# Cross-attention: operand stacks filled by DMA instead of by selection matmuls, maxima and exponentials of a head pair in one instruction

### Which function is being tuned?

```python
Q = (query @ Wq.T + bq).reshape(B, Sq, 16, 16).transpose(0, 2, 1, 3)
K = (key_value @ Wk.T + bk)...   # same shape; V likewise
scores = jnp.einsum('bhqd,bhkd->bhqk', Q, K) / np.sqrt(16)
attn = jax.nn.softmax(scores, axis=-1)
context = jnp.einsum('bhqk,bhkd->bhqd', attn, V)
output = context.transpose(0, 2, 1, 3).reshape(B, Sq, 256) @ W_o.T + b_o
x = output + query
return (x - mu) / jnp.sqrt(var + 1e-5) * ln_gamma + ln_beta
```

### What was edited?

Q and K are projected with the features reordered, so that the rows of each half of the partitions belong to one head of each pair. ScalarE writes their high parts from PSUM, VectorE the low parts, also from PSUM. Six DMA transfers per batch (16 partitions, 4 pairs, Q and K, 512 elements: 256 KB each) copy the parts into the stacks. The parts have one buffer; the stacks have four. The ones in the stack are set once. The maxima are turned before they are negated and split. Maxima and exponentials of a pair are one instruction each on 1024 elements; the maxima have one pair of banks. The slot order is new, the projections run two batches ahead, the output two slots later; the loop body has four slots in place of two.

```diff
+            def fill_stack(b, r4):
+
+                wait(sp, exp_done, PAIRS * (b - 3))
+                sp.wait_ge(qk_lo_done, KT * (b + 1))
+                for place in range(3):
+                    for side in range(2):
+                        row = HALF * side + DK * place
+                        sp.dma_start(
+                            stack[r4][row:row + DK].rearrange("p l a m s -> p l a (m s)").bitcast(F32),
+                            qk_parts[HALF * side:HALF * (side + 1), PLACES[place]].rearrange("p i m s -> p i (m s)").bitcast(F32),
+                        ).then_inc(stack_in[r4 % 2], 16)
...
+            def max_rows(b, r4, m):
+                sp.wait_ge(neg_lo_done, KT * b + m + 1)
+                for part in range(2):
+                    row = PARTS + part
+                    sp.dma_start(stack[r4][row:row + HALF + 1:HALF, :, 0, m, :].bitcast(F32),
+                                 neg_max[m][part][:, :].bitcast(F32)).then_inc(max_rows_in[m], 16)
...
+            def slot(n, r4):
+                if live(n - 1):
+                    max_rows(n - 1, (r4 - 1) % RING, 1)
+                if live(n + 1):
+                    fill_stack(n + 1, (r4 + 1) % RING)
+                if live(n + 4) and not (isinstance(n, int) and n + 4 < 2):
+                    load_xc(n + 4, r4 % 2)
...
-                elif what == "stack":
-                    pair = use[5]
-                    m, f, j = pair // MP, pair // 2 % 2, pair % 2
-                    pe.wait_ge(qk_lo_done, 4 * b + 2 * m + f + 1)
-                    bank_read(n, k)
-                    for a in range(2):
-                        mm = nc.tensor.matmul(ps[:, a * S:(a + 1) * S], sel[:, f, a, j, :], qk_parts[m][f][:, a, :],
-                                              start=True, stop=True)
-                    mm.then_inc(stack_full, 1)
...
+            def maxima(n, r4, s):
+                m, pl = s // MP, s % MP
+                if s == 0:
+                    pe.wait_ge(stack_in[r4 % 2], 48 * (n - r4 % 2) + 96)
+                wait(pe, max_done, PAIRS * n + s)
+                for t in range(KT):
+                    for side in range(2):
+                        rows = slice(HALF * side, HALF * side + PARTS)
+                        mm = nc.tensor.matmul(max_ps[:, side, t, :], stack[r4][rows, pl, 0, m, t * P:(t + 1) * P],
+                                              stack[r4][rows, pl, 1, m, :], start=True, stop=True)
+                mm.then_inc(max_full, 1)
...
+            def slot(n, r4):
+                for s in range(PAIRS):
+                    if live(n):
+                        maxima(n, r4, s)
+                    if live(n - 1):
+                        scores(n - 1, (r4 - 1) % RING, s)
+                    if s == 0:
+                        if live(n - 1):
+                            turn_maxima(n - 1, (r4 - 1) % RING, 1)
+                        if live(n - 2):
+                            products_with_v(n - 2, (r4 - 2) % RING, GROUPS - 1)
+                    elif s % 2 == 0:
+                        if s == 4 and live(n):
+                            turn_maxima(n, r4, 0)
+                        if live(n - 1):
+                            products_with_v(n - 1, (r4 - 1) % RING, s // 2 - 1)
+                        if s == 2 and live(n - 2):
+                            turn_context(n - 2, (r4 - 2) % RING)
+                        if s == 6 and live(n - 2):
+                            turn_back(n - 2)
+                    elif s == 1:
+                        if live(n - 3):
+                            project_out(n - 3)
+                    elif s == 7:
+                        if live(n + 2):
+                            project_v(n + 2, (r4 + 2) % RING)
+                    elif live(n + 2):
+                        project_qk(n + 2, (r4 + 2) % RING, s // 2 - 1)
...
+            def qk_high(b, r4, m):
+                if m == 0:
+
+                    prev = (r4 - 1) % 2
+                    if live(b - 1):
+                        act.wait_ge(stack_in[prev], 48 * (b - 1 - prev) + 96)
+                act.wait_ge(qk_full, KT * b + m + 1)
+                nc.scalar.activation(qk_parts[:, Q_HI, m, :], qk_ps[m][:, 0:S], ACT.Identity,
+                                     bias=bias_qk[:, 2 * m:2 * m + 1])
...
+            def exponentials(b, s):
+                act.wait_ge(score_full, PAIRS * b + s + 1)
+                p0 = 2 * (s % MP)
+                nc.scalar.activation(probs[:, p0:p0 + 2].rearrange("p h t s -> p (h t s)"),
+                                     score_ps[:, :, :, :].rearrange("p e t s -> p (e t s)"),
+                                     ACT.Exp, scale=SCALE).then_inc(exp_done, 1)
...
+            def reduce_maxima(n, s):
+                m, pl = s // MP, s % MP
+                dve.wait_ge(max_full, PAIRS * n + s + 1)
+                nc.vector.tensor_reduce(row_max[m][:, :, :, pl].rearrange("p t e -> p e t"), max_ps[:, :, :, :], AX.X,
+                                        ALU.max).then_inc(max_done, 1)
...
+            def qk_low(b, m):
+                dve.wait_ge(qk_hi_done, KT * b + m + 1)
+                nc.vector.scalar_tensor_tensor(out=qk_parts[:, Q_LO, m, :], in0=qk_ps[m][:, 0:S],
+                                               scalar=bias_qk[:, 2 * m:2 * m + 1], in1=qk_parts[:, Q_HI, m, :],
+                                               op0=ALU.add, op1=ALU.subtract)
...
-            def split_qk_hi(b, m):
-
-                for f in range(2):
-                    if f == 0:
-                        wait(pool, qk_raw_done, 2 * b + m + 1)
-                    nc.gpsimd.tensor_tensor(qk_parts[m][f][:, :, :], qk_raw[m][:, :, :],
-                                            one_col[:, :].unsqueeze(2).broadcast_to([P, 2, S]),
-                                            ALU.mult).then_inc(qk_hi_done, 1)
```

More of the change, by code:

```diff
@@ L45 @@
 ROWS = PARTS + 2
+RING = 4
 EPS = 1e-5
 SCALE = 1.0 / DK ** 0.5
[L53 to L64, removed]
+FIRST_SLOT, LAST_SLOT = -2, B + 3
 LOOP_FROM, LOOP_TO = 4, B - 4
+Q_LO, Q_HI, K_HI, K_LO = range(4)
+PLACES = (slice(Q_HI, K_HI + 1), slice(Q_LO, K_HI + 1, 2), slice(Q_HI, K_LO + 1, 2))
 def live(batch):
     return not isinstance(batch, int) or 0 <= batch < B
[L73 to L98, removed]
 def wait(eng, sem, value):
@@ L109, in slots, with xattn_kernel @@
     for n in range(FIRST_SLOT, LOOP_FROM):
-        slot(n, n % 2)
+        slot(n, n % RING)
         if n == 0 and after_slot_0:
             after_slot_0()
-    with eng.Fori(LOOP_FROM, LOOP_TO, 2) as n:
-        slot(n, 0)
-        slot(n + 1, 1)
+    with eng.Fori(LOOP_FROM // RING, LOOP_TO // RING) as k:
+        for i in range(RING):
+            slot(k * RING + i, i)
     for n in range(LOOP_TO, LAST_SLOT + 1):
-        slot(n, n % 2)
-def xattn_kernel(nc, x_t, c_t, x, w, b_q_k, b_v, rows, select, ident_in, ones_rows_in, out):
+        slot(n, n % RING)
+def xattn_kernel(nc, x_t, c_t, x, w, b_q_k, b_v, rows, ident_in, out):
     with ExitStack() as ctx:
@@ L145, in xattn_kernel @@
         xc_lo = [sb(f"xc_lo{p}", [P, 2, KT, S], F32R) for p in range(2)]
[L146 to L153, removed]
+        qk_parts = sb("qk_parts", [P, 4, KT, S], F32R)
+        stack = [sb(f"stack{p}", [P, MP, 2, KT, S], F32R) for p in range(RING)]
+        v_ones = [sb(f"v_ones{p}", [P, KT, H, 2 * DK]) for p in range(RING)]
+        row_max = [sb(f"row_max{m}", [P, KT, 2, MP]) for m in range(KT)]
+        neg_max = [[sb(f"neg_max{m}{part}", [2 * MP, S], F32R) for part in range(2)] for m in range(KT)]
         probs = sb("probs", [P, 2 * GH, KT, S])
@@ L163, in xattn_kernel @@
         mean_var = [sb(f"mean_var{p}", [P, KT, 2]) for p in range(2)]
-        log_var = sb("log_var", [P, KT])
-        rstd = sb("rstd", [P, KT])
+        log_var = [sb(f"log_var{p}", [P, KT]) for p in range(2)]
+        rstd = [sb(f"rstd{p}", [P, KT]) for p in range(2)]
         eps_col = sb("eps_col", [P, 1])
@@ L168, in xattn_kernel, with ps @@
         normed = [sb(f"normed{p}", [P, KT, D]) for p in range(2)]
[L171 to L180, removed]
+        def ps(name, shape):
+            return ctx.enter_context(nc.psum_tensor(name, shape, F32))
+        max_ps = ps("max_ps", [P, 2, KT, S])
+        score_ps = ps("score_ps", [P, 2, KT, S])
+        ctx_ps = ps("ctx_ps", [P, 512])
+        bank_a, bank_b, bank_c = ps("bank_a", [P, 512]), ps("bank_b", [P, 512]), ps("bank_c", [P, 512])
+        qk_ps = [bank_b, bank_c]
+        turn_ps = [bank_a, bank_c]
+        x_first_in, weights_in, weights_rest_in = sem("x_first_in"), sem("weights_in"), sem("weights_rest_in")
+        consts_in, rows_in, ones_in = sem("consts_in"), sem("rows_in"), sem("ones_in")
+        weights_split, consts_done, ones_set, ones_tile_set = (
+            sem("weights_split"), sem("consts_done"), sem("ones_set"), sem("ones_tile_set"))
         bias_prod, bias_out_done = sem("bias_prod"), sem("bias_out_done")
@@ L207, in xattn_kernel @@
         block = ctx.enter_context(nc.Block())
```

(244 more changed lines are left out.)

363 lines of the change are left out of this document (81 added, 282 removed).

### What does the profiler show before the change?

One profiled execution on the slowest core, in us unless ns is written; L12 is line 12 of the kernel. 1 busy time (PEld: TensorE's weight loads), 2 busy tenths in 40 slices (PEclk: granted clock), 3 DMA queues, 4 the chain that ended last, 5 costly groups with the idle time before them and its releaser, 6 DMA issues.

```text
span 828.0 us, 19953 instructions
## 1 busy us (share of the span) xinstructions
PE 695.9 (84%) x6660; PEld 529.9 (64%) x6660; DVE 675.4 (82%) x1104; ACT 578.8 (70%) x1217; POOL 516.2 (62%) x416
## 2 busy tenths in 40 slices
PE   3888889888988888988888998888988888988884
PEld 2666667666766666767666766566766666667653
DVE  5788878889887889878889788889888889887863
ACT  2487867677776677777777687667777677777773
POOL 6445656577665677656677566677666577664444
PEclk9799989899999999999999899999999999999999
DMA  6011111011110111111011111011111011100011
GB/s 200 2 41 41 40 53 51 17 52 46 45 52 19 47 52 52 39 52 38 28 52 52 39 52 44 22 52 52 40 51 52 14 52 52 42 27 29 15 41 39
DMA packets 38298, 37.00 MB, mean 45 GB/s; under 512 B 3584, under 2 KB 37504, under 8 KB 38272
## 3 DMA queue, kind: packets, MB, share of 16 engines
q1 hardware_dynamic: 38272, 36.65, 13.9%
HBM read 27.20 MB, written 8.39 MB: 43 GB/s over the span
## 4 chain that ended last, share of the span: by engine, by line
DVE 45%; PE 38%; issue 12%; ACT 2%; DVEq 1%; DMA 1%; POOL 0%; SPq 0%
DVE row_max L547 18%; DVE qk_parts L535 17%; PE shared L281 14%; PE max_ps L405 9%; PE shared L326 5%; PE ctx_ps L382 5%; DVE neg_max L515 4%; PE score_ps L416 3%; DVE z L579 2%; DVE inv_sum L524 2%; ACT probs L481 1%; PE shared L343 1%; DVE context L526 1%; DVE neg_max L517 1%; DMA xc_raw<-in_c_t 1%
## 5 line engine op out<-in xcount | busy, mean ns | idle before, releaser
L547 DVE TENSOR_REDUCE row_max<-max_ps 128x2 f32<-128x512 f32 x512 | 328.8, 684 | 114.8 <-PE max_ps L405 114.1
L481 ACT ACTIVATE probs<-score_ps 128x512 f32<-128x512 f32 x512 | 279.8, 606 | 69.7 <-PE score_ps L416 69.5
L639 POOL TENSOR_TENSOR qk_parts<-qk_raw,one_col 128x512 fp32r<-128x512 f32 x128 | 132.2, 1053 | 255.0 <-ACT qk_raw L450 253.2
L454 ACT ACTIVATE stack<-shared,ones_rows 128x512 fp32r<-128x512 f32 x256 | 175.3, 699 | 38.1 <-PE shared L326 36.7
L405 PE MATMUL max_ps<-stack 48*128 48x256 f32 x1024 | 134.8, 339 | 55.1 <-DVE row_max L547 53.6
L535 DVE TENSOR_TENSOR qk_parts<-qk_raw,qk_parts 64x512 fp32r<-64x512 f32 x128 | 172.0, 1344 | 4.0
L405 PEld LDWEIGHTS max_ps<-stack 48*128 48x128 f32 x1024 | 80.9, 191 | 95.7 <-DVE row_max L547 45.1
L382 PE MATMUL ctx_ps<-probs,v_ones 128*32 128x256 f32 x2048 | 138.3, 388 | 0.6 <-ACT ctx_t L488 0.6
L326 PE MATMUL shared<-qk_parts,sel 128*128 128x256 f32 x512 | 118.2, 326 | 2.8 <-DVE qk_parts L535 2.8
L326 PEld LDWEIGHTS shared<-qk_parts,sel 128*128 128x128 f32 x512 | 79.9, 201 | 54.1 <-issue 38.1
L416 PE MATMUL score_ps<-stack 50*128 50x256 f32 x1024 | 105.9, 285 | 1.9 <-ACT probs L481 1.8
(11 more groups left out here) (58 smaller groups left out, 1103.0 us busy)
## 6 DMA issues: line engine op xcount, KB each, us to landing
xc_raw<-in_x_t SPq DMA_DIRECT2D x32, 256.0 KB, 2.7
xc_raw<-in_c_t SPq DMA_DIRECT2D x32, 256.0 KB, 3.0
x_in<-in_x SPq DMA_DIRECT2D x32, 256.0 KB, 3.5
out<-normed SPq DMA_DIRECT2D x32, 256.0 KB, 2.2
stack<-neg_max_t SPq DMA_DIRECT2D x256, 4.0 KB
w_raw<-in_w SPq DMA_DIRECT2D x2, 512.0 KB, 6.6
sel_raw<-in_select SPq DMA_DIRECT2D x1, 512.0 KB, 6.1
row_params<-in_rows SPq DMA_DIRECT2D x1, 384.0 KB, 5.4
```

Of the source, the lines that this page charges most:

```text
L454: nc.scalar.activation(stack[bp][:, use[5], :, :].rearrange("p a s -> p (a s)"), ps[:, :], ACT.Identity, bias=ones_rows[:, 0:1]).then_inc( ...
L481: nc.scalar.activation(probs[:, GH * (g % 2) + 2 * p + side, :, :], score_ps[side][:, :, :], ACT.Exp, scale=SCALE).then_inc(exp_done, 1)
L547: nc.vector.tensor_reduce(row_max[:, :, side, 2 * g + p], max_ps[side][:, :, :], AX.X, ALU.max).then_inc(max_done, 1)
L639: nc.gpsimd.tensor_tensor(qk_parts[m][f][:, :, :], qk_raw[m][:, :, :], one_col[:, :].unsqueeze(2).broadcast_to([P, 2, S]), ALU.mult).then_ ...
```

### How fast was the old version?

| | before |
|---|---|
| median time | 828.15 us |
| profiled execution | 829.83 us, span 828.0 us |
| TensorE busy | 695.9 us (84%), 6660 matmuls |
| VectorE busy | 675.4 us (82%) |
| ScalarE busy | 578.8 us (70%) |
| GpSimd busy | 516.2 us (62%) |
| selection matmuls (L326), TensorE | 118.2 us |
| stack eviction (L454), ScalarE | 175.3 us |
| exponentials (L481), ScalarE | 279.8 us, 512 x 606 ns |
| high parts of Q and K (L639), GpSimd | 132.2 us |
| data moved by DMA | 37.00 MB |

### Did it help?

The kernel now needs 24.7% more time.

The changed kernel takes 1034.56 us (median of 10 runs, 1029.57 to 1037.17). The kernel before, timed beside it, took 831.89 us in the median of ten runs, some of which fell in a slower state of the chip; with these left out the ratio is 1.2469, 95% interval 1.2433 to 1.2505: a quarter slower. The profiled execution took 1038.2 us, its span 1036.4 us.

What follows compares the result with a forecast made beforehand. The prediction took TensorE, near 18 to 19 us a batch, as the bound and expected 20 to 20.5 us a batch; 32 x 20.3 us plus 58 us of start and drain gave 708 us, range 660 to 780.

Steps and rivals of the forecast that it cites:

- the price of the copies: Six transfers into the stacks, 1.5 MB a batch: at some 318 GB/s about 5 us, plus two more for landing.
- a window of 7.5 us: Time for the copies between the turned maxima early in a slot and the next high parts at half slot.
- this ring: Copies must fit before the next high parts, because the parts have one buffer; about 7.5 us, perhaps a microsecond lost.
- its worst case: Copies one after another at 2.7 us each: 16 us of copies, 28 us a batch, kernel about 960; slower overall 0.07.
- 12 us for the rest: In the slow-copy case, the five eighths of a slot that surround the 16 us of copies in a 28 us batch.
- The way to the other side: Transfers going one after another at the loads' 2.7 us: copies 16 us, batch 28, kernel about 960; slower overall 0.07.
- VectorE fell: VectorE's work per batch falls from 21 to about 16 us, through cheaper subtractions and fewer maxima.
- a maximum of 1024 elements: On VectorE, eight row maxima of about 1.2 us replace sixteen of 684 ns: 9.6 us against 10.9.
- the low parts 456 to 475 ns (425): VectorE's four subtractions at 1344 ns, 5.4 us a batch, become four of about 425 ns, 1.7 us.
- TensorE as the bound: TensorE loses selection matmuls, 3.7 us a batch, stands near 18 to 19 and bounds the batch at 20 to 20.5.
- start, drain: Time outside the steady batches, lengthening from 48 to about 58 us by the deeper pipeline.
- the work that was taken off the engines: Per batch, ScalarE loses 5.5 us of stack eviction, GpSimd 4.1 of high parts, TensorE 3.7; VectorE falls from 21 to 16.

### Why was the prediction wrong?

The forecast was 708 us, 20.3 us a batch, range 660 to 780, with 0.07 for slower. The kernel took 1034.56 us, 1.247 times the time before.

**Main cause, shown by runs.** The six transfers a batch that fill the stacks write 256 KB each into 16 neighbouring partitions. In that shape they land one after another, 2.24 us apart, which is 117 GB/s, with all 16 DMA engines occupied; loads and a store of the same size on 128 partitions, in the same queue, land 0.7 us apart. A fill takes 15.9 us in the median, and the kernel waits for it once in every batch, because the parts that are copied have a single buffer. With nothing changed but the distance of the 16 target partitions, 3 or 4 apart in place of 1, the copies landed 1.51 and 1.14 us apart, the fill took 11.6 and 9.3 us and the kernel 891.13 and 852.75 us (one run each; at distance 4 the scores are not those of the reference, at distance 3 they are). With distance 4 and a second buffer for the parts it took 697.16 us.

**The step that failed: the price of the copies.** The forecast took 318 GB/s, at which the queue had moved loads and stores of whole 128-partition tiles, and so 5 us and 2 for the landing. The rate of one shape of transfer was carried over to another. The 1.5 MB took 16 us, not 7: six times 2.24 us, and some 2.5 us of start and landing. The forecast then set a window of 7.5 us against the 7 and found that it "just fits".

The Trainium skill (SBUF — State Buffer, the section on the DMA port swizzle) says that DMA reaches SBUF through 16 ports, that groups of four neighbouring partitions share one, and that partitions 0 to 15 lie on 4 ports, with some 109 GB/s at most. The trace comes near it, with 117 GB/s between landings and 114 GB/s in a stretch that was all copies; both lie above the page's figure, and the measurement decides. By the map of the same section of the Trainium skill distance 4 reaches 8 ports of one half, an estimate of 218 GB/s; the runs gave 230 GB/s, half the time between landings. Why both rates lie some 6% above, and that it is the port and not some other property of neighbours, was not tried separately.

**How the slow copies reach the time.** The parts have one buffer. ScalarE's next high parts wait for the fill, and its exponentials wait behind them. So a batch is the fill (its median) plus what must happen between its end and the next fill: 15.9 + 15.1 = 31.0 us measured; 11.6 + 14.8 = 26.4 at distance 3; 9.3 + 14.6 = 23.9 at distance 4. The forecast had this ring right, in its worst case, with 12 us for the rest. In the changed kernel 1.2 us of the 3 us between are TensorE's clock: it runs nothing for some 10 us, and the twelve matmuls after the wait are at half clock (granted 0.50, the 1.2 GHz level) and take 2.86 us, where with distance 4 and two buffers they take 1.62. What the rest of the 3 us is was not traced.

**A second way that the forecast did not have.** With two buffers for the parts alone the kernel took 810.07 us, 0.980 of before, and not 700. The 8 KB rows of maxima go through the same queue after the copies, landed 8 to 10 us after their issue in the batches shown, and the scores waited for them: TensorE stood 42.3 us for the rows, and 18.7 us more for the copies themselves. With distance 4 as well, these waits fell to 2.6 and 4.5 us and the kernel by 113 us. Most of the rest of the 113 are 23 us of waits whose releaser the profile does not show, and 33 us for which the same matmuls were busy longer, at a mean granted clock of 0.902 against 0.946.

**The way to the other side.** The forecast named it: six copies one after another at the 2.7 us of a load, 16 us in all, 28 us a batch, 960 us. That is nearly what happened: the copies do land one after another, a fill takes 15.9 us and a batch 31.0. That 2.24 us lies near 2.7 is luck, though. The 2.7 us were the time of one load from issue to landing, and loads that queue behind each other land 0.7 us apart; the 2.24 us are the price of the targets' shape. The chance was set too low, since no row of before showed a transfer of this shape at a size that gave its rate.

**What was right.** VectorE fell to 501.2 us, 15.7 us a batch (16 forecast); a maximum of 1024 elements takes 1221 ns (1.2 us forecast, from a slope between two different instructions, which happened to hold); the low parts 456 to 475 ns (425). With the copies out of the way, by distance 4 and two buffers, a batch costs 19.1 us against 20.3 forecast, with TensorE as the bound, and the kernel 697 us against 708. That the two times lie so near is partly luck: the batches are 38 us cheaper in all, and start, drain and what the four slow first batches cost more come to 86 us where 58 were forecast. In that kernel the work that was taken off the engines is a gain of about 130 us; in the changed kernel the copies took it and 200 more. That the gain holds with the right scores is not shown: distance 3 with two buffers was not run.

### What carries over to other kernels?

Price a transfer by one of its own shape: how many partitions it writes and how they lie, not by the bytes alone and not by the rate of full-height loads. Moving work from an engine to DMA frees the engine but puts a latency into the ring of buffers; write down the ring (fill, wait, produce, fill) and give it a second buffer, or it adds to the batch in full. Small transfers that the next step needs must not stand in the queue behind bulk ones.

### What did the runs show that was not expected?

The order of rows in the stack is free as long as Q and K agree, and so is the choice of target partitions: at the same bytes, packets and source, spacing them 3 apart took the fill from 15.9 to 11.6 us. An issue of such a transfer holds SyncE for 0.6 us, and up to 1.8 us in the batch shown; six of them make 4.4 to 5.3 us, a third of the fill, while the first copies are already moving. With distance 4 and two buffers most batches take about 18.4 us, but one in every four takes 20.3 to 20.8 us (a few others 19.7). In each of these TensorE stands 1.8 to 2.3 us before a matmul of the maxima, and the profile shows no releaser. The loop body has four slots; whether the turn of the loop costs this was not tried.
